# Folding a layer-norm shift and a bias into graph weights by a first row instead of column means, with the norm split around a sort

**Trace summary.** One profiled execution on the slowest core, in us unless ns is written; L12 is line 12 of the kernel. 1 busy time (PEld: TensorE's weight loads), 2 busy tenths in 40 slices (PEclk: granted clock), 3 DMA queues, 4 the chain that ended last, 5 costly groups with the idle time before them and its releaser, 6 DMA issues.

```text
span 4085.6 us, 58075 instructions
## 1 busy us (share of the span) xinstructions
PE 2974.0 (73%) x9559; PEld 1969.2 (48%) x9559; DVE 1402.8 (34%) x2808; ACT 505.1 (12%) x942; POOL 2903.8 (71%) x3093
## 2 busy tenths in 40 slices
PE   8998677877788777767766666666666666666669
PEld 3444455555555544444444444444444444444447
DVE  6886222323223222222223333333333333333332
ACT  3333000101001000000011111111111111111110
POOL 1677777777777777777777777777777777777740
PEclk9999799999999878888888788888788878887889
DMA  6999444666655444444444343443443443434426
GB/s 195 330 327 329 126 146 146 185 194 187 197 170 179 141 136 140 131 140 140 127 128 117 114 117 114 117 116 115 117 116 115 116 117 114 117 114 117 116 81 181
DMA packets 281431, 615.68 MB, mean 151 GB/s; under 512 B 79643, under 2 KB 156165, under 8 KB 268806
## 3 DMA queue, kind: packets, MB, share of 16 engines
q0 software_dynamic: 147072, 401.80, 33.8%
q1 hardware_dynamic: 119042, 200.53, 14.2%
q10 hardware_dynamic: 14980, 10.48, 0.8%
HBM read 467.20 MB, written 145.35 MB: 150 GB/s over the span
## 4 chain that ended last, share of the span: by engine, by line
POOL 48%; issue 21%; PE 15%; DVE 9%; DMA 6%; ACT 0%; POOLq 0%; DVEq 0%; ACTq 0%; SPq 0%
POOL messages L681 47%; PE ps_sum L1647 7%; DMA messages<-table,rows_now 6%; PE ps_q L1551 4%; PE ps_q L1846 2%; DVE onehot L1150 2%; DVE onehot L1145 2%; DVE rows_now L1238 1%; DVE h_block L1316 1%; DVE stats L1038 0%; DVE xn L1053 0%; PE ps_q L1692 0%; DVE h_block L1322 0%; DVE carry L1324 0%; DVE newton L1044 0%
## 5 line engine op out<-in xcount | busy, mean ns | idle before, releaser
L681 POOL DMA_INDIRECT messages<-table,rows_now x2728 | 2582.6, 947 | 831.7 <-issue 805.8
L1647 PE MATMUL ps_sum<-messages,onehot 128*128 128x256 f32 x5984 | 1804.5, 457 | 934.5 <-DMA messages<-table,rows_now 889.6
L1647 PEld LDWEIGHTS ps_sum<-messages,onehot 128*128 128x128 f32 x5984 | 1301.1, 226 | 1418.7 <-DMA messages<-table,rows_now 1039.5
L1551 PE MATMUL ps_q<-w_rel,x_t 128*128 128x512 f32 x1568 | 692.9, 595 | 0.3 <-ACT x_t L824 0.3
L1316 DVE TENSOR_TENSOR h_block<-ps_sum,carry 128x256 f32<-128x256 f32 x98 | 41.6, 424 | 1250.4 <-PE ps_sum L1647 1219.4
L1551 PEld LDWEIGHTS ps_q<-w_rel,x_t 128*128 128x128 f32 x1568 | 296.5, 192 | 334.7 <-issue 319.6
L1239 DVE TENSOR_TENSOR onehot<-ps_tr,edge_col 128x2048 f32<-128x2048 f32 x196 | 448.9, 2291 | 0.0
L681 POOL DMA_INDIRECT messages<-table,edge_row x264 | 250.4, 949 | 179.4 <-DMA table<-table_out 82.4
L1066 DVE TENSOR_TENSOR table_out<-ps_q,bias 128x512 f32<-128x512 f32 x196 | 135.5, 691 | 386.5 <-PE ps_q L1551 383.1
L1322 DVE TENSOR_TENSOR h_block<-h_block,ps_sum 64x256 f32<-64x256 f32 x98 | 41.6, 425 | 628.4 <-PE ps_sum L1647 628.4
L844 ACT ACTIVATE table_out<-table_out 128x512 f32<-128x512 f32 x196 | 118.4, 626 | 491.8 <-DVE table_out L1066 275.8
(11 more groups left out here) (214 smaller groups left out, 1435.9 us busy)
## 6 DMA issues: line engine op xcount, KB each, us to landing
table<-table_out SPq DMA_DIRECT2D x96, 1024.0 KB, 4.9
carried<-table SPq DMA_DIRECT2D x3968, 1.0 KB
carried<-table ACTq DMA_DIRECT2D x3968, 1.0 KB
messages<-table,rows_now POOLq DMA_INDIRECT x2728
spilled_messages<-messages SPq DMA_DIRECT2D x44, 512.0 KB, 6.2
messages<-spilled_messages SPq DMA_DIRECT2D x176, 128.0 KB, 2.9
w_rel<-slice_weights_t SPq DMA_DIRECT2D x50, 256.0 KB, 3.7
slice_weights_t<-weights_t SPq DMA_DIRECT2D x49, 256.0 KB, 2.4
```

Of the source, the lines that this page charges most:

```text
L681: pool.indirect_dma_start(out=target, out_offset=None, in_=table, in_offset=bass.IndirectOffsetOnAxis(ap=rows, axis=0)).then_inc(semaphore ...
L1551: last = mm(ps_q[c][:, :], x_t[:, slot, k * P:(k + 1) * P], w_rel[:, k, c * bank:(c + 1) * bank], start=(k == 0), stop=(k == 1))
L1647: last = mm(ps_sum[h][:, 0:dim], onehot[:, h, t, :], source, start=(t == 0), stop=(t == tiles[-1]))
```

**Starting point.**

- Time before, median of 3 (lowest, highest): 4095.47 us (4094.83, 4096.21)
- The profiled execution's own time: 4087.68 us
- Its span in the profile: 4085.6 us
- Mean granted TensorE clock: 0.871
- TensorE matmul busy: 2974.0 us (73%)
- VectorE busy: 1402.8 us (34%)
- ScalarE busy: 505.1 us (12%)
- GpSimd busy: 2903.8 us (71%)

**Task.**

```python
def _rgcn_layer(x, W, b, src, dst, edge_type, num_nodes):
    xt = jnp.einsum('ni,rio->rno', x, W)
    msg = jax.nn.relu(xt[edge_type, src] + b)
    return jax.ops.segment_sum(msg, dst, num_segments=num_nodes)

# x: (6250, 256), W: (8, 256, 256), 200000 edges, 8 edge types, all float32
h = _rgcn_layer(_layernorm(x), W0, b0, src, dst, edge_type, 6250)
h = _rgcn_layer(h, W1, b1, src, dst, edge_type, 6250)
x = x + h
x = x + _ffn(_layernorm(x))     # slice attention, after both graph layers
```

**Change tried.** The normalised rows no longer have one added to every element. Only element 0 of each row is raised by one (a unit vector), by a second small instruction after the norm, and the weights become W minus its first row plus the bias: a layer-normed row sums to zero, so subtracting one row vector from all rows of W changes nothing, and the raised element then picks out the bias. The vector "first row minus bias" is spread over all partitions by one matmul a bank, of two rows (`first_rows`, loaded by two DMAs) with a matrix of +1 and -1 (`signs`, made by GpSimd). These four matmuls stand ahead of the first two transposes on TensorE. The norm is cut in two: `begin_norm` (statistics, variance, which releases ScalarE's square root) and `end_norm` (the rest). In the loop over blocks VectorE now ends the norm of block n+2, begins that of block n+3, and then does the sorting pieces; the sorting starts at block 1 instead of block 3. The instruction that made `shift` is gone.

```diff
-        bias0_row = logits[0:1, 0:bank]
-        mean_w = weights_t[:, 0:P]
-        minus_row = weights_t[0:1, P:2 * P]
+        first_rows = table_out[0:2, 0, :]
+        signs = weights_t[0:2, 0:P]
...
-            for n in range(bank // dim):
-                sp.dma_start(bias0_row[:, n * dim:(n + 1) * dim], b0.unsqueeze(0)).then_inc(s_bias0, 16)
+            by_rel = first_rows.rearrange("p (r o) -> p r o", r=rels)
+            sp.dma_start(by_rel[0:1], w0[:, 0:1, :].rearrange("r i o -> i r o")).then_inc(s_bias0, 16)
+            sp.dma_start(by_rel[1:2], b0.unsqueeze(0).unsqueeze(0).to_broadcast([1, rels, dim])).then_inc(s_bias0, 16)
             load_w(w0, s_w0)
...
         def _(pool):
+            pool.memset(signs, 1.0).then_inc(s_signs, 1)
+            pool.wait_ge(s_signs, 1)
+            pool.affine_select(out=signs, in_=signs, compare_op=ALU.is_ge, fill=-1.0, base=0, pattern=[[0, P]],
+                               channel_multiplier=-1).then_inc(s_signs, 1)
...
-            def layer_norm(source, target, m, free, plus_one=False):
+            def begin_norm(source):
                 step(vec.bn_stats(stats[:, :], source))
                 hold(dve, s_held_dve)
                 step(vec.bn_aggr(moments[:, :], stats[:, :]))
                 vec.tensor_scalar(moments[:, 1:2], moments[:, 1:2], LN_EPS, None, ALU.add).then_inc(s_var, 1)
+
+            def end_norm(source, target, m, free, unit=False):
                 dve.wait_ge(s_std, m + 1)
                 step(vec.reciprocal(rstd[:, :], std[:, :]))
...
                 step(vec.tensor_tensor(rstd[:, :], rstd[:, :], newton[:, :], ALU.mult))
-                if plus_one:
-                    step(vec.scalar_tensor_tensor(shift[:, :], moments[:, 1:2], rstd[:, :], moments[:, 0:1],
-                                                  ALU.mult, ALU.subtract))
-                    free()
-                    vec.tensor_scalar(target, source, shift[:, :], rstd[:, :], ALU.add, ALU.mult).then_inc(s_xn, 1)
-                else:
-                    free()
-                    vec.tensor_scalar(target, source, moments[:, 0:1], rstd[:, :], ALU.subtract, ALU.mult
-                                      ).then_inc(s_xn, 1)
+                free()
+                last = vec.tensor_scalar(target, source, moments[:, 0:1], rstd[:, :], ALU.subtract, ALU.mult)
+                if unit:
+                    step(last)
+                    last = vec.tensor_scalar(target[:, 0:1], target[:, 0:1], 1.0, None, ALU.add)
+                last.then_inc(s_xn, 1)
+
+            def layer_norm(source, target, m, free, unit=False):
+                begin_norm(source)
+                end_norm(source, target, m, free, unit)
...
-            layer_norm(res_at(0), xn[:, :], 0, lambda: None, plus_one=True)
+            layer_norm(res_at(0), xn[:, :], 0, lambda: None, unit=True)
             dve.wait_ge(s_x[1], 16)
-            layer_norm(res_at(1), xn[:, :], 1, lambda: dve.wait_ge(s_tr, 1), plus_one=True)
+            layer_norm(res_at(1), xn[:, :], 1, lambda: dve.wait_ge(s_tr, 1), unit=True)
+            begin_norm(res_at(2))
             for c in range(banks):
-                dve.wait_ge(s_w0_mean, c + 1)
+                dve.wait_ge(s_w0_shift, c + 1)
+                dve.wait_ge(s_w0[c], 32)
                 for half in range(2):
                     part = w_rel[:, half, c * bank:(c + 1) * bank]
                     last = vec.tensor_tensor(part, part, ps_q[c][:, :], ALU.subtract)
...
             def table1_block(n, work=()):
                 if n + 2 < blocks:
-                    layer_norm(res_at(n + 2), xn[:, :], n + 2, lambda: dve.wait_ge(s_tr, n + 2), plus_one=True)
+                    end_norm(res_at(n + 2), xn[:, :], n + 2, lambda: dve.wait_ge(s_tr, n + 2), unit=True)
+                if n + 3 < blocks:
+                    if n + 3 in (3, 13, 25, 37):
+                        dve.wait_ge(s_x[2 + (n + 3) // 12], 16)
+                    begin_norm(res_at(n + 3))
                 for piece in work:
                     piece()
...
-            first_block, by_block = 3, 4
+            first_block, by_block = 1, 4
...
+            pe.wait_ge(s_signs, 2)
+            pe.wait_ge(s_bias0, 32)
+            for c in range(banks):
+                mm(ps_q[c][:, :], signs, first_rows[:, c * bank:(c + 1) * bank], start=True, stop=True
+                   ).then_inc(s_w0_shift, 1)
             pe.wait_ge(s_pool_const, 10)
             for m in range(2):
                 pe.wait_ge(s_xn, m + 1)
                 transpose_block(xn, m, ps_tr).then_inc(s_tr, 1)
-
-            pe.wait_ge(s_mean_w, 2)
-            pe.wait_ge(s_bias0, 16 * (bank // dim))
-            for c in range(banks):
-                pe.wait_ge(s_w0[c], 32)
-                for k in range(2):
-                    mm(ps_q[c][:, :], mean_w, w_rel[:, k, c * bank:(c + 1) * bank], start=(k == 0), stop=False)
-                mm(ps_q[c][:, :], minus_row, bias0_row, start=False, stop=True).then_inc(s_w0_mean, 1)
```

More of the change, by code:

```diff
@@ L155, in build_program @@
         w_rel = sb("w_rel", [P, 2, row])
-        shift = sb("shift", [P, 1])
         bias1 = sb("bias1", [P, dim])
@@ L282, in build_program @@
         s_carried_act = [[sem(f"s_carried_act{layer}_{slot}") for slot in range(2)] for layer in range(2)]
-        s_mean_w = sem("s_mean_w")
-        s_w0_mean = sem("s_w0_mean")
+        s_signs = sem("s_signs")
+        s_w0_shift = sem("s_w0_shift")
         s_w0_folded = sem("s_w0_folded")
@@ L1074, in _ @@
             vec.memset(res[:, blocks - 1, :], 0.0).then_inc(s_zero_rows, 1)
-            vec.memset(mean_w, 1.0 / dim).then_inc(s_mean_w, 1)
-            vec.memset(minus_row, -1.0 / dim).then_inc(s_mean_w, 1)
             pads = slice(full_groups * TILES, groups * TILES)
@@ L1107, in _ @@
             table1_block(0)
-            dve.wait_ge(s_x[2], 16)
             by_set = [tile.rearrange("p (s e) -> p s e", s=SETS) for tile in (set_dst, keys, ranked)]
@@ L1230, in _ @@
             for n in range(1, tab_blocks):
-                if n + 2 in (13, 25, 37):
-                    dve.wait_ge(s_x[2 + (n + 2) // 12], 16)
                 table1_block(n, work_of_block.get(n, ()))
```

**Effect.** About level: a run takes 0.21% less time than it did.

The changed kernel took 4086.34 us (median of 19 runs, 4074.47 to 4090.47) against 4093.73 us for the kernel before in the same comparison (19 runs, 4089.61 to 4100.74). The ratio is 0.9979, with a 95% interval of 0.9973 to 0.9986: 5.7 to 11.1 us less, 8.6 at its middle (the medians differ by 7.4). The profiled execution took 4074.47 us, its span is 4072.3 us; single executions scatter by some 3 us, so the 13 us between the two spans are not the size of the effect. The traces place the work of the first 430 us more exactly than the totals do: in the six traced kernels that share the new start, the transpose of block 2 comes 2.6 to 3.5 us sooner than before, so a trace is good to some 0.8 us.

A forecast was written before the change was run, and what follows sets the result against it. The prediction took the end of the first table, which the last gathers await, to set the kernel's end. About 6 us at the start and 11 in the sorting blocks made about 17 us less: 4078.5 us, range 4070 to 4088.

The forecast's parts named there:

- A faster table is worth what it brings to the end: First table's stage: last gathers of the first layer wait for the whole table, so an earlier end moves everything behind equally.
- The start wins about 6 us: Kernel start: the transpose of block 2, at 27.44 us before, was to come about 6 us sooner.
- The eight records of the four matmuls that spread the shift: Kernel start: small rows land near 6.2 us; eight records at 0.76 us each end near 12.4.
- the chain behind them: Kernel start, after the four matmuls: transpose, second `xn`, begun norm and first fold take until about 15.7 us.
- The norm wins 0.35 us in each block that VectorE bounds, some 11 us: Sorting blocks of the first table: 0.35 us less in about 32 of 42 blocks, 11 us, below a cap of 17.1.
- The table's gain of 17 us: First table: start and sorting blocks together about 17 us less.
- The sorting's start two blocks sooner is worth nothing: First table: an earlier sort moves the blocks VectorE bounds but removes none, so it was given nothing.
- The clock as the way to a slower time: Table stage: TensorE's granted clock falls from 0.9 to 0.8, matmuls grow about 36 us, time near 4115 us; slower: chance 0.04.

**Why the prediction had the direction and the table's gain, but not what reaches the end.**

**The main cause.** The change shortened the making of the first table by up to 18.2 us (the transpose of block 45), but the time fell by 8.6 us (ratio 0.9979, 0.9973 to 0.9986). From about 190 us on GpSimd's gathers set the pace, one every 1.25 us without a break, and only what the table had gained by the time of GpSimd's last wait reached the end. That wait ended at 197.1 us before and at 187.3 after, 9.8 us sooner; the first gather into `stage` behind the table came at 427.5 and 417.6 us, 10.0 us sooner. With the norm split only below block 24, the table ended 2.7 us later than with the whole change, and that gather came at 418.1 us and the time stayed 7.8 to 17.6 us below the kernel before. With the split norm and the sooner sorting alone the table ended at 385.1 us and the kernel took 4082.97 us; with the unit vector and the first row alone the table ended later, at 387.9, but GpSimd's last wait sooner (191.8 against 193.0), and the kernel took 4079.3 us. With 30 idle memsets, 7.5 us, on GpSimd near 324 us the gather behind the table came 8.5 us later than with the same memsets in GpSimd's first wait, and the time rose by 5.6 us (medians; 6.9 by the ratios).

**A faster table is worth what it brings to the end: wrong.** I took the gathers' 77.1 us of waiting for table stores, a sum over 56 to 372 us, as slack at the table's end. It is one wait, that of the first gather for the first seven blocks, and it ended at 80.6 us. The rows that tell the pace are those with the place of each wait. Here is where the last wait comes from, in the timelines of SyncE's queue, before the change and after it:

```profile
182.61 0.34 SPq L439 DMA_DIRECT2D table<-table_out  x1
...
186.19 3.56 SPq L503 DMA_DIRECT2D spilled_messages<-messages  x2
```

```profile
173.26 0.33 SPq L437 DMA_DIRECT2D table<-table_out  x1
...
176.57 2.91 SPq L502 DMA_DIRECT2D spilled_messages<-messages  x2
```

SyncE spills the gathered messages of a buffer behind the store of block 20, and GpSimd may not fill that buffer again before. The store and the spill come 9.4 and 9.6 us sooner, and the wait ends 9.8 us sooner. Behind it GpSimd has no wait over 0.6 us until it is past the table's end.

**What became of the rest.** SyncE issues stores and spills in one order, and a spill waits for gathers. Once the table runs ahead of GpSimd, SyncE stands before a spill with the next table store behind it. SyncE's queue in the changed kernel, in its waits from 340 to 382 us and its timeline, and then ScalarE:

```profile
SPq L502 <- DMA messages<-table,edge_row: 36.5, 9, 7.6
SPq L437 <- ACT table_out L841: 0.9, 2, 0.5
```

```profile
345.07 6.44 SPq L502 DMA_DIRECT2D spilled_messages<-messages  x2
351.56 0.50 SPq L437 DMA_DIRECT2D table<-table_out  x1
```

```profile
357.43 0.60 ACT L841 ACTIVATE table_out<-ps_q 128x512 f32<-128x512 f32 x1 [7.29 <-DMA table<-table_out]
```

The queue waited 36.5 us for gathers and 0.9 us for the table. From 200 to 400 us its waits for gathers grew from 59.5 to 79.8 us, and those for the table fell from 109.0 to 76.1. The store issued at 351.56 had stood behind two spills: its block's last relu had ended at 343.41 (342.76 and 0.65), 8.1 us before. The relu that needs its slot of `table_out` waited 7.29 us, until the store had landed, 5.9 us after its issue. The stores themselves were hardly slower: from 200 to 340 us they landed in 5.2 us at the median, 4.8 before. In this way the table gave back 4.0 of its 18.2 us before its end, and ScalarE's wait for stores in the whole stage grew from 2.1 to 37.9 us. The other 4.2 (14.2 at the end of the table against 10.0 behind it) were lost because GpSimd, busy with gathers that were already released, wasn't ready for the table's end.

**The start wins about 6 us: too much.** It won 3.5 (the transpose of block 2 at 23.97 instead of 27.44 us). Three terms were wrong. The eight records of the four matmuls that spread the shift took 7.16 us, 0.90 each instead of the 0.76 that I had put, and the chain behind them, 2.0 us to the first fold in my sum, took 3.3. TensorE had the four matmuls ahead of the first transpose, so that came at 13.59 instead of 7.25. ScalarE's square root for block 1 stands behind its copy of that transpose in program order, so VectorE's reciprocal for block 1 waited 6.86 us until 14.77, and the folds (VectorE's subtractions of the spread vector from `w_rel`), behind that norm in VectorE's order, started at 16.99 instead of about 14.4. The Trainium skill's "Perfetto Trace Analysis" (section "Tensor Engine Instruction (MATMUL, LD_WEIGHTS)") says that ScalarE, VectorE and GpSimd take their instructions strictly first in, first out; this trace agrees, with the square root ready to go by 7.90 us and run at 14.54.

The third term I had put at nothing: the eight records of block 0's first two banks, which TensorE runs ahead of the transpose of block 2. Before the change they took 3.70 us, after it 5.71:

```profile
23.36 3.70 PE L1551 MATMUL ps_q<-w_rel,x_t 128*128 128x512 f32 x8
```

```profile
18.42 5.71 PE L1560 MATMUL ps_q<-w_rel,x_t 128*128 128x512 f32 x8 [1.47 <-DVE w_rel L1105]
```

VectorE had the `xn` of block 2 ready at 23.20 us, 2.0 later than my sum; TensorE came to its transpose at 23.97 and found `xn` ready, where it had waited 0.38 us for it before. In this kernel and five variants with the same start these records took 5.7 to 6.4 us, and the transpose of block 2 never waited for `xn`. So TensorE's slow first records, and not VectorE's chain, set the transpose in the end.

**The norm wins 0.35 us in each block that VectorE bounds, some 11 us: the mechanism was right, and the size a little low.** The table's lead over the kernel before, taken at the transposes, grew from 3.5 us at block 2 to 18.2 at block 45, 14.7 in all. The longest sorting blocks took 8.17 us from transpose to transpose before and 7.7 to 7.8 after, some 0.4 less, and TensorE's wait for `xn` from 56 to 372 us fell from 17.1 to 3.7 us. With the split norm and the sooner sorting alone the lead grew by 12.4 us from block 2 to block 45, with the unit vector and the first row alone by 3.0. But the store that frees GpSimd's last wait, that of block 20, was only 9.4 us ahead: 5.9 of the 14.7.

**The table's gain of 17 us: right by luck in part.** The 18.2 us measured at block 45 are near it because two misses offset each other: the start brought 2.5 us less than I had said, the sorting blocks 3.7 more.

**The sorting's start two blocks sooner is worth nothing: right as far as GpSimd's last wait shows it.** Two variants of the changed kernel do every norm up to block 22 in one piece (but block 2's) and differ up to there in the sorting's start alone. With the sooner start the table's lead was 2.6 us at block 18, with the old one 4.1; but GpSimd's last wait ended at 191.6 and 191.8 us, which is the same within the scatter of the traces.

**The clock as the way to a slower time: it did not come.** I had read 0.9 from the page's slices for this stage, whose highest digit, 9, stands for 0.9 and above; by the stretches of the trace the granted clock was 1.00 from 60 to 340 us, the higher of the two levels, before the change (60 to 354 us) and after it, and 16 records of a block took 7.03 us in both.

**The range** of 4070 to 4088 us held 4086.34, near its upper end. The difference of 17 us that I forecast was not met: the measured 5.7 to 11.1 us leave it out. The range was 18 us wide, as much as the whole gain I expected, so that it held the median says little for the account.

**What to carry to other kernels.**

Before a faster producer is given its full gain, find the last long wait of the engine that consumes, by its place in the timeline and not by a sum over a stage: what the producer gains behind that wait is worth nothing. Where one in-order queue carries both the producer's stores and transfers that wait for the consumer, a producer that runs ahead is held back to the consumer's pace, and the profile then shows a new wait on stores that looks like a lack of bandwidth. Work placed first on an engine must be followed through the other engines' program order: four matmuls ahead of one transpose held up a square root, a norm and the folds (16.99 us instead of 14.4).

**What the runs showed of the hardware that I had not expected.**

- A matmul with two rows in its contraction cost as much as one with 128 rows at the same rate. The eight two-row records of 512 columns, the first matmuls of the changed kernel, took 7.16 us, their weight loads mostly 0.85 us apart; the 128-row records that began block 0 at 18.42 us had theirs 0.85 us apart too, until 21.96. From 24 us on, records with 128 rows came 0.43 us apart (7.03 us for 16). The ratio of 2.0 is that of the two levels of the clock, 1.2 and 2.4 GHz. The granted clock column says 1.00 for all these stretches, so the slower rate at the start is seen only in the durations.
- The two-row records did not bring the faster rate. TensorE had done nothing before them, ran them without a break from 6.50 to 13.66 us, then two transposes with gaps, and was still at the slow rate at 21.96 us. In the kernel before, which ran two transposes and, from 10.44 us, four 128-row records and two of one row, the faster rate was there by 14.47 us. The Trainium skill's "TensorE: Matmul & The Clock Gate" (section "Part 1: The HAM clock gate (the "warmup" mystery)") gives 1.2 GHz for an idle array and 2.4 for a busy one. The two rates fit these levels; that 7 us of two-row records left the rate low does not fit the second, and there the measurement decides.
- Dependent memsets on GpSimd of 128x98 elements came at 0.25 us each (7.5 us for 30), where the step from one memset to a dependent instruction of another kind had been 0.44 us (0.79 to 1.23 us in the changed kernel).
